# A retention layer's group norm on one Trainium2 core: spread variances and a square root in place of turned inverses

### What is the reference?

```python
def group_norm(R, gamma, beta, nheads):
    b, s, d = R.shape
    dh = d // nheads
    Rg = R.reshape(b, s, nheads, dh)
    mu = jnp.mean(Rg, axis=-1, keepdims=True)
    var = jnp.var(Rg, axis=-1, keepdims=True)
    Rn = (Rg - mu) * jax.lax.rsqrt(var + EPS)
    Rn = Rn * gamma.reshape(1, 1, nheads, dh) + beta.reshape(1, 1, nheads, dh)
    return Rn.reshape(b, s, d)
...
Q, K = xpos_rotate(Q), xpos_rotate(K)
QK = jnp.einsum('bihd,bjhd->bhij', Q, K)
R = jnp.einsum('bhij,bjhd->bihd', QK * decay_mask(s, scale)[None], V)
R = group_norm(R.reshape(b, s, d), gamma, beta, h)
y = R @ WO
...
# the layer after it, on the normalised sum
h = jax.nn.silu(gate) * up
return jnp.einsum('bsh,dh->bsd', h, wd)
```

### What does the change do?

The matrix `group` becomes a 128 by 128 block matrix with 1/16 in blocks of 16 by 16, and it stands as the weights of one product with the squares as the moving side. The variances so arrive in PSUM with each head's value already on its 16 rows. ScalarE takes the square root of variance plus epsilon, VectorE the reciprocal of the 128 by 256 result, and then multiplies R by it. The power on GpSimd, the spreading on ScalarE, the turning on TensorE and the read of the variances on VectorE are gone. The new product writes the half bank of psR and so has other waits; the product `down` takes over the wait for the rotation.

```diff
@@ -1902,7 +1902,7 @@
         self.rotC, self.rotS = k.sb(ctx, "rotC", [P, TS, 2 * D]), k.sb(ctx, "rotS", [P, TS, 2 * D])
         self.causal = k.sb(ctx, "causal", [P, P])
         self.carry = k.sb(ctx, "carry", [P, KC, P])
-        self.group = k.sb(ctx, "group", [P, KC, H1])
+        self.group = k.sb(ctx, "group", [P, P])
         self.parity = k.sb(ctx, "parity", [P, 2])
         self.loaded = k.sem(ctx, "n_weights")
         self.a = k.a
@@ -1913,7 +1913,7 @@
                          (self.rotC[:, :, :], a["rotC"]), (self.rotS[:, :, :], a["rotS"]),
                          (self.causal[:, :], a["causal"]), (self.carry[:, :, :], a["carry"]),
                          (self.wo[:, :, :], a["wo1"].rearrange("(k p) n -> p k n", p=P)),
-                         (self.gam[:, :], a["gamma"]), (self.bet[:, :], a["beta"]), (self.group[:, :, :], a["group"]),
+                         (self.gam[:, :], a["gamma"]), (self.bet[:, :], a["beta"]), (self.group[:, :], a["group"]),
                          (self.parity[:, :], a["parity"])):
             sp.dma_start(dst, src).then_inc(self.loaded, 16)
 
@@ -1956,12 +1956,11 @@
         state = k.sb(ctx, "state", [P, KC, P])
         snew = k.sb(ctx, "snew", [P, KC, P])
         wmean = k.sb(ctx, "wmean", [P, KC, H1])
-        var = k.sb(ctx, "n_var", [P, H1])
-        mhalves = k.sb(ctx, "n_mhalves", [P, H1])
+        mhalves = k.sb(ctx, "n_mhalves", [P, 2])
+        least = k.sb(ctx, "n_least", [P, 1])
         R = k.sb(ctx, "n_R", [P, 2, KC, P])
         sq = k.sb(ctx, "n_sq", [P, KC, P])
-        inv = k.sb(ctx, "n_inv", [P, H1])
-        spread = k.sb(ctx, "n_spread", [P, H1, DH])
+        deviation = k.sb(ctx, "n_deviation", [P, KC, P])
         RN = k.sb(ctx, "n_RN", [P, KC, P])
         RT = k.sb(ctx, "n_RT", [P, KC, P])
         FN = k.sb(ctx, "f_XN", [P, 2, D])
@@ -1975,12 +1974,13 @@
         psS = [k.ps(ctx, f"n_psS{r}", [P, 4 * P]) for r in range(4)]
         psV, psZ = psVZ[:, 0, :], psVZ[:, 1, :]
         psR, psNew = psRS[:, 0, :, :], psRS[:, 1, :, :]
-        psInv, psVar, psY = psR, psQK[:, 0:H1], psQK[:, D:]
+        psVar, psY = psR, psQK[:, D:]
         psGate, psUp = (psS[0], psS[2]), (psS[1], psS[3])
         zeroed, stat_set = k.sem(ctx, "n_zeroed"), k.sem(ctx, "n_stat_set")
         xn_ready, fn_ready = k.sem(ctx, "n_xn_ready"), k.sem(ctx, "f_xn_ready")
         tr_ready, tr_evac = k.sem(ctx, "n_tr_ready"), k.sem(ctx, "n_tr_evac")
-        sq_ready, m_ready, var_read = k.sem(ctx, "n_sq_ready"), k.sem(ctx, "n_m_ready"), k.sem(ctx, "n_var_read")
+        sq_ready, m_ready = k.sem(ctx, "n_sq_ready"), k.sem(ctx, "n_m_ready")
+        rooted, inverted = k.sem(ctx, "n_rooted"), k.sem(ctx, "n_inverted")
         rn_ready, rt_ready = k.sem(ctx, "n_rn_ready"), k.sem(ctx, "n_rt_ready")
         qk_ready, v_ready, v_evac = k.sem(ctx, "n_qk_ready"), k.sem(ctx, "n_v_ready"), k.sem(ctx, "n_v_evac")
         vpar_ready = k.sem(ctx, "n_vpar_ready")
@@ -1992,7 +1992,6 @@
         z_ready, x_added, z_added = k.sem(ctx, "n_z_ready"), k.sem(ctx, "n_x_added"), k.sem(ctx, "n_z_added")
         centre_step, centred = k.sem(ctx, "n_centre_step"), k.sem(ctx, "n_centred")
         first_added, bst_done = k.sem(ctx, "n_first_added"), k.sem(ctx, "n_bst_done")
-        inverse_done, inv_ready, inv_spread = k.sem(ctx, "n_inverse_done"), k.sem(ctx, "n_inv_ready"), k.sem(ctx, "n_inv_spread")
         stat_step, var_ready, ln_root = k.sem(ctx, "n_stat_step"), k.sem(ctx, "n_ln_var"), k.sem(ctx, "n_ln_root")
         state_step = k.sem(ctx, "n_state_step")
         i_ready, rows_used = k.sem(ctx, "n_i_ready"), k.sem(ctx, "n_rows_used")
@@ -2074,14 +2073,6 @@
                 for h in range(KC):
                     mm = pe.matmul(psQK[:, :], XT[:, c.x, h, :], wqkv[:, h, 0:2 * D], start=(h == 0), stop=(h == KC - 1))
                 mm.then_inc(qk_ready, 1)
-
-            def inverses_turned(c):
-                pe.wait_ge(inv_spread, c.g + 1)
-                pe.wait_ge(st_done, c.g + 3)
-                for h in range(KC):
-                    heads = spread[:, h * (P // DH):(h + 1) * (P // DH), :].rearrange("p h d -> p (h d)")
-                    mm = pe.transpose(psInv[:, h, :], heads, k.ident[:, :])
-                mm.then_inc(inv_ready, 1)
 
             def gate_up(c, half, masked):
                 if half == 0:
@@ -2100,7 +2091,7 @@
 
                 pe.wait_ge(st_done, c.g + 2)
                 if before:
-                    pe.wait_ge(rn_ready, before.g + 1)
+                    pe.wait_ge(rooted, before.g + 1)
                 for h in range(KC):
                     pe.matmul(psR[:, h, :], state[:, h, :], QT[:, c.x, h, :], start=(h == 0), stop=False,
                               skip_group_check=True)
@@ -2141,13 +2132,11 @@
                     mm = pe.transpose(psK[:, 1, h, :], Qr[:, h * P:(h + 1) * P], k.ident[:, :])
                 mm.then_inc(x_ready, 1)
 
-            def variances(c, rotating):
+            def variances(c):
                 pe.wait_ge(sq_ready, c.g + 1)
-                if rotating:
-                    pe.wait_ge(rot_done, rotating.g + 2)
-                for h in range(KC):
-                    mm = pe.matmul(psVar, sq[:, h, :], group[:, h, :], start=(h == 0), stop=(h == KC - 1))
-                mm.then_inc(m_ready, 1)
+                pe.wait_ge(st_done, c.g + 3)
+                pe.matmul(psVar[:, :, :].rearrange("p h t -> p (h t)"), group[:, :],
+                          sq[:, :, :].rearrange("p h t -> p (h t)"), start=True, stop=True).then_inc(m_ready, 1)
 
             def project_v(c, before):
 
@@ -2157,10 +2146,10 @@
                     mm = pe.matmul(psV, XT[:, c.x, h, :], wqkv[:, h, 2 * D:], start=(h == 0), stop=(h == KC - 1))
                 mm.then_inc(v_ready, 1)
 
-            def down(c, read):
+            def down(c, rotating):
                 pe.wait_ge(ht_done, c.g * 2 + 2)
-                if read:
-                    pe.wait_ge(var_read, read.g + 1)
+                if rotating:
+                    pe.wait_ge(rot_done, rotating.g + 2)
                 for m in range(M):
                     mm = pe.matmul(psY, HT[:, m, :], wd[:, m, :], start=(m == 0), stop=(m == M - 1))
                 mm.then_inc(y_ready, 1)
@@ -2175,8 +2164,6 @@
                     turn(Chunk(i, s, 1) if has(1) else None, three if has(-3) else None)
                 if has(0):
                     project_qk(new, has(-4))
-                if has(-2):
-                    inverses_turned(two)
                 if has(-3):
                     gate_up(three, 0, one if has(-1) else None)
                 if has(-1):
@@ -2192,11 +2179,11 @@
                 if has(-3):
                     gate_up(three, 1, one if has(-1) else None)
                 if has(-1):
-                    variances(one, new if has(0) else None)
+                    variances(one)
                 if has(0):
                     project_v(new, two if has(-2) else None)
                 if has(-3):
-                    down(three, one if has(-1) else None)
+                    down(three, new if has(0) else None)
 
             stream(pe, step)
 
@@ -2247,9 +2234,10 @@
                     ins = nc.scalar.copy(side(Vpar[par][:, c.x, :]), side(V[:, c.x, :]))
                 ins.then_inc(vpar_ready, 1)
 
-            def inverse_spread(c):
-                act.wait_ge(inverse_done, c.g + 1)
-                nc.scalar.copy(spread[:, :, :], bc(inv[:, :].unsqueeze(2), [P, H1, DH])).then_inc(inv_spread, 1)
+            def deviations(c):
+                act.wait_ge(m_ready, c.g + 1)
+                act.wait_ge(rn_ready, c.g)
+                nc.scalar.activation(deviation[:, :, :], psVar, ACT.Sqrt, bias=least[:, :]).then_inc(rooted, 1)
 
             def step(i, s, has):
                 new, one, two, three = Chunk(i, s, 0), Chunk(i, s, -1), Chunk(i, s, -2), Chunk(i, s, -3)
@@ -2268,7 +2256,7 @@
                 if has(0):
                     values(new)
                 if has(-1):
-                    inverse_spread(one)
+                    deviations(one)
 
             stream(act, step)
 
@@ -2308,11 +2296,7 @@
 
             def row_roots(g):
                 pool.wait_ge(var_ready, g + 3)
-                nc.gpsimd.tensor_tensor(rstd[:, :], spread_of[:, :], mhalves[:, 0:2], ALU.pow).then_inc(ln_root, 1)
-
-            def group_roots(c):
-                pool.wait_ge(var_read, c.g + 1)
-                nc.gpsimd.tensor_tensor(inv[:, :], var[:, :], mhalves[:, :], ALU.pow).then_inc(inverse_done, 1)
+                nc.gpsimd.tensor_tensor(rstd[:, :], spread_of[:, :], mhalves[:, :], ALU.pow).then_inc(ln_root, 1)
 
             def rest_of_opening():
 
@@ -2326,7 +2310,8 @@
                     gathered(Chunk(i, s, 3))
                 if isinstance(i, int) and i * TS + s == -2:
                     nc.gpsimd.memset(mhalves[:, :], -0.5).then_inc(stat_set, 1)
-                    pool.wait_ge(stat_set, 2)
+                    nc.gpsimd.memset(least[:, :], EPS).then_inc(stat_set, 1)
```

(18 more changed lines are left out.)

### What did one profiled run look like?

The page is one execution under the profiler, slowest core; times in us unless marked ns, Lnnn a source line. Parts: engine busy times, 40 slices in busy tenths (PEclk is TensorE's granted clock), DMA queues, the critical chain, the costliest instruction groups (busy, mean ns, idle before and its releaser), DMA issues. The chain is left out here.

```text
span 1610.8 us, 37062 instructions
## 1 busy us (share of the span) xinstructions
PE 1514.3 (94%) x13466; PEld 1246.1 (77%) x13466; DVE 922.5 (57%) x2286; ACT 610.4 (38%) x1838; POOL 683.6 (42%) x818
## 2 busy tenths in 40 slices
PE   7999989999999887788699999979999999999998
PEld 5777657777777466777699999967888888888887
DVE  6555435555556869965645555336555565565552
ACT  3444445555555653455311111113333333333331
POOL 3322223333333879960633334136454545454431
PEclk9999999999999998897899999989999999999999
DMA  7665501111100010124242222210000000000000
GB/s 210 156 148 115 118 14 29 29 29 29 48 10 18 1 53 21 52 84 156 78 135 66 74 71 69 60 50 24 21 30 20 29 20 29 20 29 20 24 8 14
DMA packets 91850, 89.03 MB, mean 55 GB/s; under 512 B 11760, under 2 KB 81520, under 8 KB 90960
## 3 DMA queue, kind: packets, MB, share of 16 engines
q1 hardware_dynamic: 52176, 45.30, 10.1%
q10 hardware_dynamic: 33072, 24.38, 5.2%
q0 software_dynamic: 6480, 17.70, 4.0%
HBM read 43.57 MB, written 22.02 MB: 41 GB/s over the span
## 5 line engine op out<-in xcount | busy, mean ns | idle before, releaser
L726 POOL TENSOR_TENSOR probs<-probs,rs 128x384 f32<-128x384 f32 x128 | 103.3, 828 | 196.0 <-DVE rs L891 195.9
L2095 PE MATMUL n_psS<-f_XT,wgu 128*128 128x128 f32 x1536 | 182.2, 275 | 0.9 <-ACT f_XT L2215 0.8
L2095 PEld LDWEIGHTS n_psS<-f_XT,wgu 128*128 128x128 f32 x1536 | 176.6, 192 | 1.7 <-ACT f_XT L2215 1.6
L1753 POOL DMA_INDIRECT XE<-token_rows,held x71 | 71.3, 1004 | 160.9 <-PE e_psX L1772 144.9
L1782 PE MATMUL e_psH<-e_XT,e_W 128*128 128x128 f32 x1136 | 133.0, 275 | 0.8 <-DVE e_W L1854 0.8
L1782 PEld LDWEIGHTS e_psH<-e_XT,e_W 128*128 128x128 f32 x1136 | 129.8, 192 | 1.1 <-DVE e_W L1854 1.0
L1792 PE MATMUL e_psY<-w_experts,e_HT 128*128 x568 | 128.4, 379 | 0.0
L1823 ACT ACTIVATE e_HT<-e_psH 128x512 f32<-128x512 f32 x71 | 42.3, 597 | 215.3 <-PE e_psH L1782 215.3
L463 PE MATMUL psKV<-wkv,XT 128*128 128x384 f32 (+1 forms) x384 | 119.1, 460 | 0.6 <-ACT XT L534 0.6
L887 DVE TENSOR_REDUCE nm<-psS 128x2 f32<-128x384 f32 x128 | 65.4, 552 | 94.4 <-PE psS L768 93.8
L1792 PEld LDWEIGHTS e_psY<-w_experts,e_HT 128*128 128x128 f32 x568 | 105.2, 190 | 12.9
(11 more groups left out here) (296 smaller groups left out, 3307.3 us busy)
## 6 DMA issues: line engine op xcount, KB each, us to landing
expert_out<-YE ACTq DMA_DIRECT2D x35, 256.0 KB, 2.1
KD<-KV ACTq DMA_DIRECT2D x128, 66.0 KB, 2.6
KD<-KV SPq DMA_DIRECT2D x128, 66.0 KB, 2.5
w_experts<-in_w ACTq DMA_DIRECT2D x10, 512.0 KB, 4.1
K<-Rec SPq DMA_DIRECT2D x8, 544.0 KB, 6.2
X<-in_x SPq DMA_DIRECT2D x8, 512.0 KB, 6.6
x_turned<-XT SPq DMA_DIRECT2D x32, 128.0 KB, 2.1
XS<-x_turned SPq DMA_DIRECT2D x8, 512.0 KB, 4.7
```

Source lines behind the costliest of these rows:

```text
L726: nc.gpsimd.tensor_tensor(probs[:, g % 4, :, :], probs[:, g % 4, :, :], bc(rs[:, g % 4, :].unsqueeze(2), [P, 2, KEYS]), ALU.mult).then_inc ...
L2095: mm = pe.matmul(bank[:, m * P:(m + 1) * P], wgu[:, h, f:f + P], FT[:, h, :], start=(m == 0 and h == 0), stop=(m == HALF - 1 and h == KC - ...
```

### What were the times without the change?

| | |
|---|---|
| median of three runs | 1612.85 us (1606.38 to 1615.53) |
| the profiled execution's own time | 1612.78 us |
| its span | 1610.8 us |
| TensorE busy | 1514.3 us (94%) |
| VectorE busy | 922.5 us (57%) |
| GpSimd busy | 683.6 us (42%) |
| ScalarE busy | 610.4 us (38%) |
| retention stage, first to last product | from 1107.9 us to the end of the span |

### What happened to the run time?

Run time went up by 0.75%.

| | before | with the change |
|---|---|---|
| median time | 1612.63 us (5 runs) | 1624.18 us (5 runs, 1621.24 to 1627.25) |
| ratio | | 1.0075, 95% interval 1.006 to 1.009 |
| span of the profiled execution | 1610.8 us | 1625.1 us |
| first score group starts | 1081.7 us | 1085.6 us |
| from there to the end of the span | 529.1 us | 539.5 us |

The last two rows part the difference of the profiled executions, 14.3 us: 3.9 us had arisen before the first score group, outside the changed work, and 10.4 us belong to the retention stage. The stage is counted from its first score group; 1107.9 us, which the table ahead of the diff gives for its first product, is the first gate product of the kernel before.

The account below looks back on a forecast made before the run. TensorE was taken to bound the stage; a serial DVE and ScalarE load would stall it, about 16.75 against 16.29 us a chunk, +0.4 us over some 28 full steps, +11 us: 1623 us, range 1607 to 1636.

Parts of the forecast that it names:

- a serial chain of a reciprocal and a table load: Per chunk on DVE and ScalarE: reciprocals 1.75 us between last mask and rotation, Silu load 1.28 us before the first gate.
- What bounds the stage: Retention and SwiGLU stage: TensorE is busy for all of a 64 us stretch at full clock.
- The reciprocal: On DVE between the last mask and the rotation: 6.2 ns a column, so 1.75 us for 256 columns.
- The table loads: On ScalarE, two of 1.28 us per chunk: Sqrt load in idle time, Silu load between RN's scaling and first gate.
- The schedule: One chunk after its scores: psR copied at 9.1 us, wanted at 8.5, 0.6 us stall, next scores at 16.8 us.
- The means said: Average chunk distance between score groups: about 16.75 us with the change against 16.29 before.
- The sum: Full steps of the stage: +0.4 us over some 28 steps is +11 us.
- TensorE's saving, the mis-sized term: On TensorE per chunk: turns 0.22 us gone, variance products 0.37 become 0.46; 0.13 us less, 4 us in all.
- Chunks with a shorter state update: Chunks whose state update is shorter: next scores start at 16.6 to 16.75 us.
- The opening: Start of the stage changes little; GpSimd's 3.0 us root goes, but TensorE never waited for it in full steps.
- The other side: Silu load lands in ScalarE's 1.75 us wait for RN, or reciprocal is cheaper: no stall, 1608 us; faster 0.08.

### Why was the prediction right, and where a term was off?

The forecast was 1623 us by a serial chain of a reciprocal and a table load; 1624.18 us were measured, and the chain was the cause. That the two times lie within 1.2 us of each other is partly luck, as said below.

The main cause of the 11.6 us: in each chunk a reciprocal of 1.74 us on DVE and a load of the Silu table of 1.28 us on ScalarE came to stand in series, between the masks of the scores and ScalarE's copy of the retention result, which TensorE needs for the state products. The steps had room for the load alone, nearly for the reciprocal alone, and not for both: the stage, from the first score group to the end, took 519.2 us with neither, 519.3 with the loads, 525.4 with the reciprocal and 539.5 with both. With the table load alone moved ahead of the scaling, where ScalarE was waiting for RN anyway, the kernel took 1609.29 us instead of 1624.18; with the reciprocal alone left out, 1602.78 us; with the root left out and so no loads, 1607.41 us; with both left out, 1601.53 us. The kernel before took 1612.63 us beside the changed one and 1611.81 us beside the four others.

- **What bounds the stage.** Said: TensorE, at full clock. It was so before, 64.00 us busy of 64; afterwards 63.25, with waits of its weight loads of 0.60 us for ScalarE's copy and 0.23 us for the hidden product in a step.
- **The reciprocal.** Said: 6.2 ns a column from the 32- and 64-column ones, 1.75 us for 256. Measured: 1.742 us.
- **The table loads.** Said: 1.28 us each, the Sqrt load in idle time, the Silu load behind the scaling. So it was; the loads alone, with the reciprocal left out, moved the stage by 0.1 us (519.3 against 519.2). The page "ScalarE: Activation LUTs" of the Trainium skill, section "Table sets: the hidden batching unit", advises batching activations by set. The runs agree only in part: with 62 loads in the stage and no reciprocal nothing was lost, and what counted was whether a load stood on the chain. The same section counts about 2.7 us for a load. The measured load is 1283 ns, and the whole switch takes no longer here: the Silu load starts 0.02 us after the scaling ends, and the Silu starts 0.01 us after the load.
- **The schedule.** Said, in us after the scores: RN ends 6.0, first gate 8.7, copy of psR 9.1, stall 0.6, second hidden product 14.05, next scores 16.8. Measured: 5.84, 8.56, 8.83, 0.60, 13.93 and 16.77. The stall came out right by two errors that cancel: TensorE was ready for the copy at 8.27 us and not at 8.5, since the turns were gone, and the copy ended 0.27 us earlier than said. The means said, 16.75 against 16.29, are both too high: four distances in a row measure 66.26 us after and 64.72 before, a mean of 16.57 against 16.18, or 0.39 us a step. The sum took 0.4, although its own means differ by 0.46, and 28 steps of that would be 13 us. The rounding was luck: from the fourth score group to the last, 28 steps, the loss measured 10.75 us.
- **TensorE's saving, the mis-sized term.** Said: 0.13 us a chunk and 4 us in all, the turns 0.22 and the new product 0.09 dearer. Measured with root and reciprocal left out: 0.24 us (16.05 against 16.29), 6.6 us over 28 steps. The new product cost nothing, as the time from it to the down product stayed 1.30 us (1.31 before). The error did not reach the forecast: in the changed kernel's full steps the turns would have stood beside the chain through DVE and ScalarE and not on it, and TensorE waited another 0.23 us ahead of the down product.
- **Chunks with a shorter state update.** Said: 16.6 to 16.75 us. Measured: 16.52, and 16.19 where a sequence ends. They are bound less tightly; in the latter TensorE waits for GpSimd's rotated keys, not for ScalarE.
- **The opening.** Said: TensorE never waited for GpSimd's 3.0 us root in the full steps, and the opening changes little. The first holds: a full step without root, reciprocal and turns is 0.24 us shorter, and the turns alone are 0.22. In the opening the root did stand on the chain, and the distance of the third and fourth score groups fell from 18.24 to 16.52 us. The second holds by luck: the reciprocal stretched the distance ahead of it from 10.02 to 11.98 us, and the first one was 0.9 us longer before, at a granted clock of 0.66 for 5 us. Together the three changed by 0.65 us.
- **The other side.** The prediction's way to 1608 us was a Silu load inside ScalarE's wait for RN. That arrangement was built and gave 1609.29 us.

In sum, as stage times from the first score group: 529.1 before; minus 9.9 for what the change takes away (6.6 in the 28 full and shorter steps, 2.9 in the opening with the root on GpSimd and the 0.9 us at the lower clock, 0.3 at the end); plus 6.2 for the reciprocal; plus 14.1 for the Silu load once the reciprocal is there; 539.5 after. Of the 6.2, 3.6 us fall in the seven steps where a sequence ends, about 0.5 us in each, 1.8 us in the opening, where the third score group comes 21.84 us after the first instead of 20.06, and 0.6 us behind the last score group.

### What carries over to other kernels?

Where the costliest engine is full, list for each helper engine how long its new instruction pushes the next thing that engine owes, and add these along the chain: two additions that fit the slack, or nearly, each by itself can fail together (0.1 and 6.2 us of the stage alone, 20.3 us together). A change of ScalarE's table was free where ScalarE would have waited; a small activation of the coming function ahead of that wait put the load there, and took 14.1 us off the stage. Work traded away from an engine with slack, here 3.0 us of GpSimd a chunk, gave nothing in the full steps; look at the opening apart, where that same work was on the chain.

### What did the runs show of the hardware that was not expected?

- Swapping four instructions of 16 columns for two of 256 in the variance product cost TensorE nothing: the time from its start to the down product is 1.31 us before, and 1.30 us with the new product and with root and reciprocal left out.
- Instructions over 128x256 elements on DVE and GpSimd take longer when they coincide. In the changed kernel the first weighted addition of the expert rows takes 0.73 us beside GpSimd's squares and the second 0.48 us alone. With the Silu table loaded earlier the key sum on GpSimd takes 0.91 us beside such an addition; in the changed kernel it takes 0.72 us without one. The rows of the changed kernel (start us, length us, engine, line, operation):

```profile
1364.41 0.61 POOL L2295 TENSOR_TENSOR n_sq<-n_R 128x256 f32<-128x256 f32 x1 [0.30 <-ACT n_R L2218]
1364.58 0.73 DVE L2389 SCALAR_TENSOR_TENSOR X<-YG,prob,X 128x256 f32 x1
...
1365.46 0.48 DVE L2389 SCALAR_TENSOR_TENSOR X<-YG,prob,X 128x256 f32 x1 [0.15 <-DVE X L2389]
```

The page "SBUF — State Buffer" of the Trainium skill, section "SBUF: two separate sides", describes a port pair that DVE with two SBUF inputs and GpSimd hold in turn. The trace agrees in part: the DVE instruction starts 0.44 us before the squares end and is 0.25 us longer. No run here isolated it, and it is not needed for the result.
